# Second half of a gated cross-attention and ternary FFN block: order of the last stage, one tap of the convolution on other engines, twelve transposes by DMA

## The edit

For tiles 20 to 31 the second outer tap leaves VectorE: ScalarE writes the product into a new buffer `tap` (`outer_product`), and GpSimd adds it to y (`add_tap`). For outputs 0 to 11 the sync queue turns the integers by a DMA transpose from `zq` to `zqT` (256 KB each); outputs 12 to 15 keep the way over TensorE and PSUM. `zqT` has four buffers in place of two, `ps_f` two in place of one; `zq` and `zqT` lie in `w2f` and `w1f`, which are free by then. The scale of an output is an operation of its own (`output_scale`). The order of all that follows the last attention step is written out anew for the five programs, and the `keep_busy` matmuls in it are gone.

```diff
-        zq = [sb(f"zq{i}", [P, HID], F16) for i in range(ZQ)]
-        zqT = [sb(f"zqT{i}", [P, HID], F16) for i in range(2)]
+        zq = [w2f[:, i * HID // 2:(i + 1) * HID // 2].bitcast(F16) for i in range(ZQ)]
+        zqT = [w1f[:, i * HID // 2:(i + 1) * HID // 2].bitcast(F16) for i in range(ZT)]
+        tap = [sb(f"tap{i}", [P, GT]) for i in range(2)]
-        ps_zq = ps_proj[:, 0:512]
-        ps_f = ps_av[:, 0:D]
+        ps_zq = ps_h[:, :]
+        ps_f = [ps_av[:, 0:D], ps_proj[:, 256:512]]
# sync queue
+            def turn_zq(v):
+                sp.wait_ge(zq_done, v + 1)
+                wait(sp, f_ready, v - ZT + 1)
+                sp.dma_start_transpose(zqT[v % ZT][:, :].rearrange("p (c n) -> p c n", n=P),
+                                       zq[v % ZQ][:, :]).then_inc(zqT_in[v % ZT], 16)
+            turn_zq(0)
+            turn_zq(1)
+            turn_zq(2)
+            turn_zq(3)
+            store(0)
+            store(1)
+            turn_zq(4)
+            turn_zq(5)
+            turn_zq(6)
+            store(2)
+            turn_zq(7)
+            store(3)
+            turn_zq(8)
+            store(4)
+            store(5)
+            store(6)
+            turn_zq(9)
+            turn_zq(10)
+            turn_zq(11)
+            for v in range(7, NB):
+                store(v)
# GpSimd
             def quantise2(v):
                 gp.wait_ge(zs_done, v + 1)
-                if 0 <= v - 3 <= len(LATE):
-                    gp.wait_ge(conv_done, FIRST_LATE + v + 1)
-                wait(gp, zqT_ready, v - ZQ + 1)
+                if v >= ZQ:
+                    gp.wait_ge(zqT_in[v % ZT], turned(v - ZQ))
+            def add_tap(T):
+                y3 = y_tile(T)
+                gp.wait_ge(tap0_done, T + 1)
+                gp.wait_ge(tap2_done, gp_taps(T))
+                gp.tensor_tensor(y3[:, :, 0:P - 1], y3[:, :, 0:P - 1], by_sequence(tap[T % 2][:, :])[:, :, 0:P - 1],
+                                 ALU.add).then_inc(conv_gp, 1)
# TensorE, ahead of the last tiles: keep_busy(3), (2), (3), (12), (2) are gone
+            hidden(20, LAST)
             project_out(NB - 2)
-            int_transpose(NB - 3, 20)
             weigh(NB - 1)
-            hidden(20, LAST)
...
# TensorE, the end
+            hidden(30, NB)
+            hidden(31, NB)
+            project_down(5)
+            project_down(6)
+            project_down(7)
+            project_down(8)
+            y_transpose(12)
+            y_transpose(13)
+            y_transpose(14)
+            y_transpose(15)
+            project_down(9)
+            zq_transpose(12)
+            project_down(10)
+            zq_transpose(13)
+            project_down(11)
+            project_down(12)
+            zq_transpose(14)
+            project_down(13)
+            zq_transpose(15)
+            project_down(14)
+            project_down(15)
# ScalarE
+            def outer_product(T):
+                c = T % NC_
+                if T >= FOLDED:
+                    act.wait_ge(h_ready, T + 1)
+                    h3 = by_sequence(late_bank(T)[:, :])
+                else:
+                    act.wait_ge(scaled_dve, dve_tiles(T) + 1)
+                    h3 = by_sequence(hid[T % HB][:, :])
+                wait(act, conv_gp, gp_taps(T - 2))
+                act.activation(by_sequence(tap[T % 2][:, :])[:, :, 0:P - 1], h3[:, :, 1:P], ACT.Copy,
+                               scale=conv[:, 4 * c + 2:4 * c + 3]).then_inc(tap2_done, 1)
# VectorE: outer_taps is first_tap and last_tap; tiles 20 to 31 have first_tap alone
+            def first_tap(T):
                 dve.wait_ge(tap1_done, T + 1)
+                if T >= FOLDED:
+                    dve.wait_ge(tap2_done, gp_taps(T))
                 dve.scalar_tensor_tensor(y3[:, :, 1:P], h3[:, :, 0:P - 1], conv[:, 4 * c:4 * c + 1], y3[:, :, 1:P],
                                          ALU.mult, ALU.add).then_inc(tap0_done, 1)
...
-            for v in range(NB):
-                if v + 3 < LAST:
-                    token_scale(v + 3)
-                if LAST <= v + 2 < NB:
-                    token_scale(v + 2)
-                residual2(v)
-                if v <= len(LATE):
-                    outer_taps(FIRST_LATE + 3 + v)
+            residual2(2)
+            token_scale(8)
+            first_tap(28)
+            residual2(3)
+            first_tap(29)
+            residual2(4)
+            token_scale(9)
+            first_tap(30)
+            residual2(5)
+            first_tap(31)
+            residual2(6)
+            token_scale(10)
+            token_scale(11)
+            residual2(7)
+            token_scale(12)
+            token_scale(13)
+            residual2(8)
+            residual2(9)
+            token_scale(14)
+            residual2(10)
+            token_scale(15)
...
```

More of the change, by code:

```diff
@@ L48 @@
 FIRST_LATE = 20
-LATE = {v: FIRST_LATE + 4 + v for v in range(8)}
+ON_GP = 20
+BY_PE = 12
 LAST = NB - SB
 FOLDED = (NGRP - 1) * NC_
-OPENED = {v: [v + 4] for v in range(LAST - 4)}
-OPENED.update({LAST - 3: [LAST, LAST + 1], LAST - 2: [LAST + 2], LAST - 1: [LAST + 3]})
 ZQ = 4
+ZT = 4
 def wait(eng, sem, value):
@@ L209, in build @@
             sem("conv_done"), sem("z_done"))
-        zT_ready, zmax_step, zs_done, zdeq_done, zq_done, zqT_ready, zqT_done, f_ready, res_done = (
+        zT_ready, zmax_step, zs_done, zdeq_done, zq_done, f_ready, res_done = (
             sem("zT_ready"), sem("zmax_step"), sem("zs_done"), sem("zdeq_done"), sem("zq_done"),
-            sem("zqT_ready"), sem("zqT_done"), sem("f_ready"), sem("res_done"))
+            sem("f_ready"), sem("res_done"))
+        zqT_in = [sem(f"zqT_in{i}") for i in range(ZT)]
+        tap2_done, conv_gp = sem("tap2_done"), sem("conv_gp")
+        zqT_ready, zqT_done = sem("zqT_ready"), sem("zqT_done")
         stored = sem("stored")
@@ L245, in loaded, with turned, gp_taps, finished @@
             return 16 * (i // CB + 1)
+        def turned(v):
+            return 16 * (v // ZT + 1)
+        def gp_taps(T):
+            return T - ON_GP + 1
+        def finished(eng, T):
+            eng.wait_ge(conv_done, min(T + 1, ON_GP))
+            wait(eng, conv_gp, gp_taps(T))
         @block.sync
@@ L279, in _, with store @@
                 load_c(i)
-            for v in range(NB):
+            def turn_zq(v):
[3 more added lines that the diff above has]
+                                       zq[v % ZQ][:, :]).then_inc(zqT_in[v % ZT], 16)
+            def store(v):
                 sp.wait_ge(res_done, v + 1)
                 sp.dma_start(out[v * P:(v + 1) * P, :], xres[:, v * D:(v + 1) * D]).then_inc(stored, 16)
+            turn_zq(0)
[19 more added lines that the diff above has]
+                store(v)
             sp.wait_ge(stored, 16 * NB)
@@ L354, in quantise2, with output_scale @@
                 gp.wait_ge(zs_done, v + 1)
-                if 0 <= v - 3 <= len(LATE):
-                    gp.wait_ge(conv_done, FIRST_LATE + v + 1)
-                wait(gp, zqT_ready, v - ZQ + 1)
+                if v >= ZQ:
+                    gp.wait_ge(zqT_in[v % ZT], turned(v - ZQ))
                 gp.tensor_scalar(zq[v % ZQ][:, :], z[v], zmax[:, 4 * v + 2:4 * v + 3], ROUND16,
                                  ALU.mult, ALU.add).then_inc(zq_done, 1)
+            def output_scale(v):
+                gp.wait_ge(zs_done, v + 1)
                 gp.tensor_scalar(zdeq[:, v:v + 1], zmax[:, 4 * v + 1:4 * v + 2], w_deq[:, 0:1], None,
                                  ALU.mult).then_inc(zdeq_done, 1)
+            def add_tap(T):
[4 more added lines that the diff above has]
+                                 ALU.add).then_inc(conv_gp, 1)
             norm1(0)
@@ L383, in _ @@
             round1(NB - 2)
+            output_scale(0)
+            add_tap(20)
+            quantise2(1)
             norm2(NB - 1)
-            quantise2(1)
+            output_scale(1)
+            quantise2(2)
             round1(NB - 1)
-            for v in range(2, NB):
-                quantise2(v)
+            add_tap(21)
+            quantise2(3)
+            output_scale(2)
+            output_scale(3)
+            add_tap(22)
+            quantise2(4)
+            add_tap(23)
+            add_tap(24)
+            quantise2(5)
+            add_tap(25)
+            quantise2(6)
+            add_tap(26)
+            output_scale(4)
+            add_tap(27)
+            quantise2(7)
+            add_tap(28)
+            quantise2(8)
+            add_tap(29)
+            output_scale(5)
+            output_scale(6)
+            add_tap(30)
+            add_tap(31)
+            quantise2(9)
+            output_scale(7)
+            quantise2(10)
+            quantise2(11)
+            output_scale(8)
+            quantise2(12)
+            output_scale(9)
+            quantise2(13)
+            output_scale(10)
+            output_scale(11)
+            output_scale(12)
+            quantise2(14)
+            quantise2(15)
+            output_scale(13)
```

(179 more changed lines are left out.)

## The computation

```python
def bit_linear(x, w):                       # w to -1, 0, 1 times a mean
    return einsum('bsd,hd->bsh', act_quant(x), weight_quant(w))
def act_quant(x):                           # one scale for each token
    scale = 127.0 / clip(max(abs(x), axis=-1), 1e-05)
    return clip(round(x * scale), -128, 127) / scale

x = x + tanh(g_xattn) * attention(layernorm(x), ctx, ctx)
h = bit_linear(layernorm(x), w1)            # 256 -> 1024
h = depthwise_conv1d(h, conv_w, conv_b)     # 3 taps along the tokens
x = x + tanh(g_ffn) * bit_linear(silu(h), w2)   # 1024 -> 256
```

## Where the time went without the edit

| what | value |
|---|---|
| time, median of three runs | 236.0 us (234.7 to 236.79) |
| profiled execution: span | 235.2 us |
| PE (TensorE) busy | 215.8 us, 92% |
| DVE (VectorE) busy | 190.4 us, 81% |
| ACT (ScalarE) busy | 161.9 us, 69% |
| POOL (GpSimd) busy | 122.2 us, 52% |
| last attention matmul in the chain of waits ends | at 164.88 us of the span |
| chain that ended last | PE 68%, DVE 21%, issue 5%, ACT 3% |

### Profiler output for the unedited kernel

How to read it: one execution, slowest core, us unless ns; L and a number is a source line. 1 busy time by engine, 2 the same in 40 slices (tenths; PEclk the granted TensorE clock), 3 DMA queues, 4 the chain that set the end, 5 groups by cost and what they waited for, 6 DMA issues and landing times.

```text
span 235.2 us, 6424 instructions
## 1 busy us (share of the span) xinstructions
PE 215.8 (92%) x2439; PEld 180.1 (77%) x2452; DVE 190.4 (81%) x387; ACT 161.9 (69%) x318; POOL 122.2 (52%) x229
## 2 busy tenths in 40 slices
PE   7999999997999999999999999989985699997974
PEld 7887787886878787887878878768783588886963
DVE  4163548789798999999999999999899859999671
ACT  2557768777687888989889788667933356674741
POOL 2421326364365757668677576657567224433470
PEclk9999999999999999999999999999999589999999
DMA  5982011010110101100000000000000000111111
GB/s 168 370 270 67 3 49 38 10 46 3 45 47 3 46 3 45 40 11 22 3 3 3 3 0 3 1 3 0 3 0 0 24 25 22 47 46 45 49 52 60
DMA packets 9488, 9.86 MB, mean 42 GB/s; under 512 B 1010, under 2 KB 9202, under 8 KB 9458
## 3 DMA queue, kind: packets, MB, share of 16 engines
q1 hardware_dynamic: 9458, 9.46, 12.2%
HBM read 7.36 MB, written 2.10 MB: 40 GB/s over the span
## 4 chain that ended last, share of the span: by engine, by line
PE 68%; DVE 21%; issue 5%; ACT 3%; DMA 1%; POOL 1%; SPq 0%; ACTq 0%; DVEq 0%; POOLq 0%
PE ps_score L464 10%; PE ps_proj L430 8%; PE ps_proj L509 6%; PE ps_av L487 6%; PE ps_max L474 6%; PE ps_proj L422 5%; DVE zmax L1151 5%; PE ps_proj L413 4%; PE ps_h L568 4%; PE ps_av L707 4%; DVE y L1041 4%; DVE y L1044 3%; DVE smax L987 3%; PE ps_av L497 2%; PE ps_proj L401 2%
## 5 line engine op out<-in xcount | busy, mean ns | idle before, releaser
L987 DVE TENSOR_REDUCE smax<-ps_max 128x8 f32<-128x1024 f32 x31 | 37.9, 1223 | 13.9 <-PE ps_max L474 10.7
L789 ACT ACTIVATE prob<-ps_score 128x1024 f32<-128x1024 f32 x32 | 32.7, 1023 | 17.8 <-PE ps_score L464 16.9
L464 PE MATMUL ps_score<-Qs,KT 32*128 32x128 f32 x512 | 37.1, 283 | 2.0 <-DVE smax L987 0.8
L464 PEld LDWEIGHTS ps_score<-Qs,KT 32*128 32x128 f32 x512 | 31.3, 186 | 9.3 <-issue 5.0
L474 PE MATMUL ps_max<-KT,QT 32*128 32x256 f32 x248 | 35.1, 400 | 0.0
L359 POOL TENSOR_SCALAR zq<-y,zmax 128x1024 f16<-128x1024 f32 x16 | 17.9, 1119 | 29.1 <-issue 18.1
L1151 DVE TENSOR_REDUCE zmax<-y 128x1 f32<-128x1024 f32 x16 | 19.4, 1214 | 5.3 <-ACT y L935 5.3
L336 POOL TENSOR_SCALAR xn<-xn,qa 128x256 f32<-128x256 f32 x16 | 8.1, 508 | 28.1 <-DVE qa L1027 28.1
L829 ACT ACTIVATE y<-hid,conv 128x512 f32<-128x512 f32 x24 | 18.6, 807 | 4.3 <-DVE hid L1034 3.9
L707 PE MATMUL ps_av<-w2q,zqT 128*128 128x256 f16 x128 | 17.4, 281 | 4.3 <-ACT zqT L941 2.6
L474 PEld LDWEIGHTS ps_max<-KT,QT 32*128 32x128 f32 x248 | 21.1, 184 | 0.1
(11 more groups left out here) (140 smaller groups left out, 551.9 us busy)
## 6 DMA issues: line engine op xcount, KB each, us to landing
cin<-ctxT SPq DMA_DIRECT2D x16, 128.0 KB, 2.1
xres<-x SPq DMA_DIRECT2D x16, 128.0 KB, 2.5
out<-xres SPq DMA_DIRECT2D x16, 128.0 KB, 1.7
w1f<-w1T SPq DMA_DIRECT2D x1, 1024.0 KB, 6.2
w2f<-w2T SPq DMA_DIRECT2D x1, 1024.0 KB, 8.1
wk<-wkT SPq DMA_DIRECT2D x1, 256.0 KB, 2.8
wv<-wvT SPq DMA_DIRECT2D x1, 256.0 KB, 4.4
wq<-wqT SPq DMA_DIRECT2D x1, 256.0 KB, 4.6
```

The source lines that it names most:

```text
L464: mm = pe.matmul(ps_score[:, i * 512 + j * P:i * 512 + (j + 1) * P], KT[b % 3][rows, j * P:(j + 1) * P], Qs[rows, j * P:(j + 1) * P], star ...
L789: act.activation(prob[pair][:, :], ps_score[:, :], ACT.Exp, scale=DH ** -0.5).then_inc(exp_done, 1)
L987: dve.tensor_reduce(dst, first_max(n, pair)[:, :].rearrange("p (g t e k) -> p g t e k", g=PG, t=KD, e=2), AX.X, ALU.max).then_inc(max_done, 1)
```

## Measured

Run time went down by 5.4%.

The changed kernel takes 223.7 us (median of four runs, 222.9 to 223.9) against 235.8 us: the ratio is 0.946, with a 95% interval of 0.943 to 0.950. The profiled execution took 222.9 us, with a span of 221.1 us against 235.2 us.

What follows compares the result with a forecast made beforehand. The prediction took VectorE to bound most of the 70 us stage after the last attention step. Its sum was 236.0 - 9.0 (tap) - 2 (hole) + 3 (new waits) = 228 us, between 220 and 238.

Steps and rivals of the forecast that it cites:

- twelve taps of 0.75 us: Last stage, tiles 20 to 31: taking the second outer tap off VectorE saves 12 x 0.75 = 9.0 us.
- all VectorE's: From about 194 to 217 us, the chain of waits repeats a VectorE cycle of 3.36 us per output.
- engines with room: Last stage: ScalarE gains twelve products of about 0.75 us, GpSimd twelve sums, 15.7 us in all; both were said to fit.
- the hole at 180 to 190 us: Before the cycle, VectorE idled half of 5 us at clock 0.50; starting outputs earlier may spare some 2 us.
- The tail: Outputs 12 to 15 go one by one through TensorE and ScalarE; stays a chain, loosened by two ps_f buffers; no size given.
- The 3 us set against the gain: Last stage: about 3 us of new waits from GpSimd's sums, transposes sharing a queue with stores, and missing filler matmuls.
- The forecast's way to 240 us: Twelve DMA transposes of about 5 us each in series from about 170 us end near 230; chance of slower 0.14.
- one of the doubts: Last stage: TensorE without its filler matmuls, one of three sources of the about 3 us of new waits.

Runs made afterwards that it cites:

- one unfit order: The changed kernel with all sixteen transposes of the integers by TensorE, copied by ScalarE, one accumulator for outputs 0 to 8, before its order was fitted: 235.7 us, ratio 0.996.

## Review

### Why the forecast of 228 us held as a time, and which of its steps did not

What was measured, as shares of the time before and in the order in which the parts were added. VectorE's work and waits are those from the start of its first token scale to the end of its last residual, in one profiled execution (the order of rows two to four was fitted to TensorE's transposes and one accumulator; the last two rows stand by themselves):

| kernel | ratio to before | VectorE's work, us | its waits, us |
|---|---|---|---|
| before | 1 | 57.2 | 9.2 |
| new order alone | 0.982 | 56.5 | 5.2 |
| and the tap moved | 0.974 | 47.5 | 12.2 |
| and the DMA transposes | 0.953 | 47.3 | 7.3 |
| changed: second accumulator and its own order too | 0.946 | 48.0 | 4.2 |
| old order with the tap moved, nothing else | 0.998 | 49.4 | 16.4 |
| changed, with the tap back on VectorE | 0.971 | 56.4 | 2.4 |

**The main cause.** The stage after the attention ends when VectorE has done its work and its waits. The change shortened that stage by 14.2 us in the profile, 9.2 us of work and 5.0 us of waits, and the work taken off paid only where the rest of the change kept the waits from growing in its place. The second tap taken off VectorE with nothing else changed gained nothing that can be measured (ratio 0.998, interval 0.994 to 1.001), because VectorE's waits grew by 7.2 us as its work fell by 7.8 us: TensorE was as full as VectorE in the kernel before, busy in all 10.00 us from 195 to 205 us where VectorE was busy in 9.69. With the new order, the DMA transposes and the second accumulator in place, the same tap is worth 2.5% of the time before, 5.5 to 6 us: 229.2 us with the tap on VectorE, 223.7 us without. The other half of the gain, 2.9%, is there with the tap still on VectorE; it comes from keeping VectorE fed, with waits of 2.4 us in place of 9.2.

**Step by step.** The forecast said that VectorE sets the pace, and so that twelve taps of 0.75 us would take 9.0 us off. The load was read rightly: VectorE's work fell by 9.2 us, and by some 8 to 9 us in three pairs of kernels that differ in the tap alone. The step that failed is that a cycle "all VectorE's" in the chain of waits makes its removal worth its time. The chain shows the slowest loop, not how close the next one is. TensorE's own work for an output took 3.29 us of VectorE's cycle of 3.36 us, which leaves 0.07 us of room (an estimate). And behind that cycle stood a loop over one PSUM accumulator, TensorE's projection and transposes, ScalarE's taps and SiLU, and VectorE's reduction and residual. With the tap moved, and its product put ahead of the SiLU on ScalarE, that loop took 3.49 us, so there was nothing to gain. The forecast had the product and the sum land on "engines with room"; a share of busy time says nothing about work added inside a loop of waits.

**What was mis-sized.** For the hole at 180 to 190 us the forecast allowed 2 us. VectorE's waits up to its second output cycle at 194 us fell from 3.0 to 0.8 us, so this was right. The tail was called "a chain" that two accumulators loosen, and the sum had no term for it. From 217 us on, VectorE of before waited 6.2 us for projections and a SiLU; in the last stretch of the changed kernel, from 210 us on, it waits 2.5 us. Some 3.7 us are missing in the sum here. The 3 us set against the gain for new waits did not come in that size: the waits in the middle of the new stage, between these two stretches, are 0.9 us. So the sum of -9 - 2 + 3 = -8 us came out smaller than the measured 12.2 us for terms that were left out or set too high, while its largest term rested on the order, the transposes and the accumulator and not on the tap alone. That the time came within 5 us of the forecast is in part luck: the term of 9 us by itself was worth nothing, and of the order, the transposes and the second accumulator, which made it pay, the sum had only the 2 us of the hole.

**The rival.** The forecast's way to 240 us was DMA transposes at 5 us each in series. That price stood on no row. They take 2.8 us from issue to landing and 1.24 us each of the sync queue's time. They gain instead: put into a kernel of the new order in which TensorE had made all sixteen transposes, they took 2.1%, 5 us, off the time, with VectorE's waits down from 12.2 to 7.3 us and its work the same. They take twelve copies of 0.60 us from ScalarE and twelve blocks of transposes from TensorE, which in that kernel was busy in all of 190 to 200 us, and both feed VectorE. The shares of the second accumulator and of the changed kernel's own order, together the last 0.7%, were not told apart.

**What bounds it now.** GpSimd's sums took 1313 ns each, as forecast from a like one, and made GpSimd as full as VectorE (33.1 and 33.4 of 36 us from 170 to 206 us). With half of each sum left out, some 7 us less of GpSimd's work, the kernel took 220.9 us in place of 223.7, under 3 us less. So the chain of waits that now runs through GpSimd does not show a bound by one engine. The gain of the tap was cut in the same way: VectorE's work fell by 8.4 us between the two new kernels that differ in it, and the stage by 6.7 us.

**The filler matmuls.** That they would be missed was one of the doubts. From 180 to 185 us the granted clock is 0.66 in the changed kernel, but before, with them, it was 0.84 there and 0.50 in the next 5 us. No run takes them out or puts them back alone, so their share is not shown.

### What to carry to other kernels

Before work is moved off the engine that the chain of waits runs through, find the next loop: follow the waits of that engine's neighbours once around, through the one buffer or accumulator that they share, and compare its length with the cycle that is to shrink. Look also for a second engine that is busy all through that cycle, as TensorE was here. A removal pays no further than these allow until they are shortened too. To tell the parts apart, split the limiting engine's time into work and waits in each variant, and fit the order of a variant before its time is read: one unfit order cost 5 us and looked like a verdict on the DMA.

### What the runs showed of the hardware

In the changed kernel a DMA transpose of 128 x 1024 float16 from SBUF to SBUF landed in 2.7 to 3.4 us (median 2.8), with stores on the same queue, and held that queue for 1.24 us (median). A sum of two inputs on GpSimd next to a VectorE busy in 33 of 36 us took 1.31 us on average, as a like sum did before, and VectorE's reduction of 128 x 1024 stayed at 1.21 us. Not all was untouched: VectorE's first taps that read `hid` from SBUF took between 0.73 and 1.55 us, and the two longest, 1.44 and 1.55 us, began 0.1 to 0.2 us after a rounding on GpSimd; those that read PSUM took 0.73 to 0.75 us.
